# A recommendation tower: the first chunk's rows of twelve small tables from one-hot products

## The edit

The one-hot products now cover all 512 samples instead of 384, so a product fills the whole bank, and a comparison has 1,536 elements a partition in place of 1,152. The gathers of chunk 0 for the twelve tables are gone, and so are their groups: 16 groups are left of 19, 60 gathers of 72. Every fill now waits for the last table. The order of the steps is rewritten, with a group after each table, and VectorE, not ScalarE, copies the groups that lie between the tables.

```diff
@@ -32,7 +32,7 @@
 
 
 ORDER = (
-    "wwwwgwwgwwgwwgwwgwwgwwgwffwgfgwwgfwwgwpwgffffpgTg1g2ffffp3TggT1g2g3ffffp1T21323"
+    "wwgwwgwwgwwgwwgwwgwwgwwgwwgwwgwwgwwg" "ffffpgffffpgT1gffffpg2T31ffffp2T31T21323"
 )
 STEPS = {"w": "whole", "g": "group", "f": "fill", "p": "pack", "T": "tiles", "1": "layer1", "2": "layer2",
          "3": "layer3"}
@@ -69,8 +69,7 @@
     TG = 4
 
     GROUPS = [(c, first, min(first + TG, NF)) for c in range(CHUNKS)
-              for first in range(WHOLE if c else 0, NF, TG)]
-    B1 = B - P
+              for first in range(WHOLE, NF, TG)]
     ROWBUFS = 2
     TABLEBUFS = 5
     LAYERS_AFTER = 7
@@ -125,18 +124,18 @@
         def sem(name):
             return ctx.enter_context(nc.semaphore(name))
 
-        ids_sb = sb("ids_sb", [P, NF + (CHUNKS - 1) * NG], I32)
+        ids_sb = sb("ids_sb", [P, CHUNKS * NG], I32)
         ident = sb("ident", [P, P])
-        rows = sb("rows", [P, ROWBUFS, NF, P])
+        rows = sb("rows", [P, ROWBUFS, NG, P])
         rows_t = sb("rows_t", [P, CHUNKS, P, NF])
-        ids_wide = sb("ids_wide", [TP, TABLEBUFS, B1], I32)
+        ids_wide = sb("ids_wide", [TP, TABLEBUFS, B], I32)
         row_no = sb("row_no", [TP, BLOCKS])
         minus_row_no = sb("minus_row_no", [TP, BLOCKS])
-        distance = sb("distance", [TP, ACT_BLOCKS, B1])
+        distance = sb("distance", [TP, ACT_BLOCKS, B])
         table_sb = sb("table_sb", [TP, TABLEBUFS, BLOCKS * P])
         table_hi = sb("table_hi", [TP, PARTBUFS, BLOCKS * P], F32R)
         table_lo = sb("table_lo", [TP, PARTBUFS, BLOCKS * P], F32R)
-        onehot = sb("onehot", [TP, PARTBUFS, BLOCKS, B1], F32R)
+        onehot = sb("onehot", [TP, PARTBUFS, BLOCKS, B], F32R)
         prods = sb("prods", [P, NF, NQ])
         packed = sb("packed", [P, CHUNKS, NPACKED])
         packed_t = sb("packed_t", [P, KT, P])
@@ -233,7 +232,7 @@
 
         def dve_turns(n):
 
-            return n > turn_at["whole", WHOLE - 1] and (len(turns) - n) % 2 == 1
+            return turns[n][0] == "group" and (n < turn_at["whole", WHOLE - 1] or (len(turns) - n) % 2 == 1)
 
         def wait_turns(eng, n):
 
@@ -269,7 +268,7 @@
                     sp.wait_ge(dve_onehot, 2 * (k - TABLEBUFS + 1))
                     sp.wait_ge(distance_made, ACT_BLOCKS * (k - TABLEBUFS + 1))
                 sp.dma_start(ids_wide[:, k % TABLEBUFS, :],
-                             ids_whole[k:k + 1, :].to_broadcast([TP, B1])).then_inc(ids_wide_in[k], 16)
+                             ids_whole[k:k + 1, :].to_broadcast([TP, B])).then_inc(ids_wide_in[k], 16)
                 sp.dma_start(table_sb[:, k % TABLEBUFS, :],
                              tables[k].rearrange("(p b) d -> p (b d)", b=BLOCKS)).then_inc(table_in[k], 16)
                 if k == LAYERS_AFTER:
@@ -302,7 +301,7 @@
                                                  if c1 == c - ROWBUFS and first1 < end))
                 for slot in range(first, end):
                     nc.gpsimd.indirect_dma_start(
-                        out=rows[:, c % ROWBUFS, slot, :], out_offset=None, in_=tables[slot][:, :],
+                        out=rows[:, c % ROWBUFS, slot - WHOLE, :], out_offset=None, in_=tables[slot][:, :],
                         in_offset=bass.IndirectOffsetOnAxis(ap=ids_sb[:, column:column + 1], axis=0)
                     ).then_inc(gathered[n], 16)
                     column += 1
@@ -329,7 +328,7 @@
                             else:
                                 pe.wait_ge(act_onehot, k + 1)
                         last = nc.tensor.matmul(
-                            ps[:].rearrange("d a b -> d (a b)")[:, 0:B1],
+                            ps[:].rearrange("d a b -> d (a b)")[:, 0:B],
                             part[:, k % PARTBUFS, b * P:(b + 1) * P], onehot[:, k % PARTBUFS, b, :],
                             start=(b == HALVES[0][0] and part is table_hi),
                             stop=(b == HALVES[1][-1] and part is table_lo))
@@ -341,17 +340,14 @@
                 ps = turn_bank(turn_at["group", n])
                 pe.wait_ge(gathered[n], 16 * (end - first))
                 for slot in range(first, end):
-                    last = nc.tensor.transpose(ps[:, slot - first, :], rows[:, c % ROWBUFS, slot, :], ident[:])
+                    last = nc.tensor.transpose(ps[:, slot - first, :], rows[:, c % ROWBUFS, slot - WHOLE, :], ident[:])
                 last.then_inc(turned, 1)
 
             def fill(x):
                 c, f = x
                 if f == 0:
 
-                    needed = [turn_at["group", n] for n in groups_of(c)]
-                    if c > 0:
-                        needed.append(turn_at["whole", WHOLE - 1])
-                    wait_turns(pe, max(needed))
+                    wait_turns(pe, max([turn_at["group", n] for n in groups_of(c)] + [turn_at["whole", WHOLE - 1]]))
                 bank_free(pe, "fill", x)
                 for k in range(FILLG):
                     m = FILLG * f + k
@@ -504,7 +500,7 @@
                 dve.wait_ge(ids_wide_in[k], 16)
 
                 blocks = HALVES[h][:-1]
-                shape = [TP, len(blocks), B1]
+                shape = [TP, len(blocks), B]
                 nc.vector.tensor_tensor(
                     onehot[:, k % PARTBUFS, blocks[0]:blocks[-1] + 1, :],
                     ids_wide[:, k % TABLEBUFS, :].unsqueeze(1).to_broadcast(shape),
@@ -543,8 +539,8 @@
                     onehots(k + AHEAD)
                 if h == 1:
                     act.wait_ge(product_done, 2 * (k + 1))
-                    nc.scalar.copy(rows_t[:, 1:, :, k].rearrange("d c b -> d (c b)"),
-                                   turned_ps[turn_at["whole", k] % 2][:].rearrange("d a b -> d (a b)")[:, 0:B1]
+                    nc.scalar.copy(rows_t[:, :, :, k].rearrange("d c b -> d (c b)"),
+                                   turned_ps[turn_at["whole", k] % 2][:].rearrange("d a b -> d (a b)")[:, 0:B]
                                    ).then_inc(act_turned, 1)
 
             def group(n):
@@ -652,8 +648,8 @@
     w1[:n_dense] = a["W_top1"][n_rows - n_dense:]
     arrays = {
         "dense": a["dense_ctx"],
-        "ids": np.ascontiguousarray(np.concatenate([ids[0]] + [ids[c][:, WHOLE:] for c in range(1, B // P)], axis=1)),
-        "ids_whole": np.ascontiguousarray(ids[1:, :, :WHOLE].transpose(2, 0, 1).reshape(WHOLE, B - P)),
+        "ids": np.ascontiguousarray(np.concatenate([ids[c][:, WHOLE:] for c in range(B // P)], axis=1)),
+        "ids_whole": np.ascontiguousarray(ids[:, :, :WHOLE].transpose(2, 0, 1).reshape(WHOLE, B)),
         "w1": w1, "w2": a["W_top2"],
         "w3": np.ascontiguousarray(a["W_top3"].reshape(-1, P).T),
         "b1": np.ascontiguousarray(a["b_top1"].reshape(-1, P).T),
```

## The program it belongs to

```python
e = jnp.stack([tbl_0[ids[:, 0]], tbl_1[ids[:, 1]], ..., tbl_26[ids[:, 26]]], axis=1)   # (512, 27, 128)
dot = jnp.einsum('bnd,bmd->bnm', e, e)
z = dot.reshape(512, 27 * 27)[:, [i * 27 + j for j in range(1, 27) for i in range(j)]]
h = jnp.concatenate([z, dense_ctx], axis=1)               # (512, 367)
h = jnp.maximum(h @ W_top1 + b_top1, 0.0)                 # (512, 512)
h = jnp.maximum(h @ W_top2 + b_top2, 0.0)                 # (512, 256)
y = h @ W_top3                                            # (512, 1)
```

## Baseline

| | before |
|---|---|
| time, median of 3 runs | 119.47 us (119.23 to 121.96) |
| the profiled execution's own time | 118.63 us |
| its span | 116.8 us |
| busy TensorE (PE) | 86.2 us, 74% |
| busy VectorE (DVE) | 63.3 us, 54% |
| busy ScalarE (ACT) | 66.8 us, 57% |
| busy GpSimd (POOL) | 72.1 us, 62% |
| chain that ended last | POOL 59%, issue 21%, PE 12%, DMA 4% |
| moved by DMA | 14.98 MB, mean 128 GB/s |

### Profiler output for the unedited kernel

The page is one execution under the profiler, slowest core; times in us unless marked ns, Lnnn a source line. Parts: engine busy times, 40 slices in busy tenths (PEclk is TensorE's granted clock), DMA queues, the critical chain, the costliest instruction groups (busy, mean ns, idle before and its releaser), DMA issues.

```text
span 116.8 us, 3455 instructions
## 1 busy us (share of the span) xinstructions
PE 86.2 (74%) x1476; PEld 77.9 (67%) x1476; DVE 63.3 (54%) x95; ACT 66.8 (57%) x141; POOL 72.1 (62%) x79
## 2 busy tenths in 40 slices
PE   0019984997987797997789854399956985579992
PEld 0029974986886695886779533399745873579970
DVE  3099999949889989946650025114116312334220
ACT  5099999699999999579634514122207160125120
POOL 2777876777777777777777777777777760000000
PEclk9999999599999999999999999859999999999999
DMA  2999999999989321122112122112212120000000
GB/s 41 218 368 381 380 380 302 308 358 322 357 299 205 136 67 45 51 51 66 46 48 73 45 51 67 51 45 67 51 51 66 46 51 22 6 6 0 0 0 6
DMA packets 7809, 14.98 MB, mean 128 GB/s; under 512 B 2673, under 2 KB 4721, under 8 KB 7794
## 3 DMA queue, kind: packets, MB, share of 16 engines
q1 hardware_dynamic: 5490, 10.04, 27.1%
q0 software_dynamic: 2304, 4.72, 14.2%
HBM read 14.75 MB, written 0.00 MB: 126 GB/s over the span
## 4 chain that ended last, share of the span: by engine, by line
POOL 59%; issue 21%; PE 12%; DMA 4%; POOLq 1%; DVE 1%; ACT 0%; DVEq 0%; ACTq 0%
POOL rows L304 59%; PE turned_ps L386 2%; DMA rows<-in_tbl,ids_sb 2%; PE prod_ps L360 2%; PE turned_ps L398 2%; DMA ids_sb<-in_ids 2%; PE mlp_ps_dve L386 1%; PE mlp_ps_act L386 1%; POOLq L118 1%; PE mlp_ps_dve L406 1%; PE mlp_ps_dve L398 1%; PE mlp_ps_act L398 1%; PE turned_ps L406 1%; DVE prods L421 0%; PE turned_ps L344 0%
## 5 line engine op out<-in xcount | busy, mean ns | idle before, releaser
L304 POOL DMA_INDIRECT rows<-in_tbl,ids_sb x72 | 71.3, 990 | 22.9 <-issue 21.6
L331 PE MATMUL turned_ps<-onehot,table_hi 128*128 128x384 f32 x96 | 23.9, 374 | 14.4 <-ACT table_hi L560 8.2
L508 DVE TENSOR_TENSOR onehot<-ids_wide,flipped_ps 128x1152 fp32r<-128x1152 int32 x24 | 31.4, 1347 | 3.7 <-DMA ids_wide<-in_ids_whole 3.7
L331 PEld LDWEIGHTS turned_ps<-onehot,table_hi 128*128 128x128 f32 x96 | 18.0, 206 | 16.5 <-ACT rows_t L546 8.3
L331 PE MATMUL turned_ps<-onehot,table_lo 128*128 128x384 f32 x96 | 22.6, 360 | 0.0
L331 PEld LDWEIGHTS turned_ps<-onehot,table_lo 128*128 128x128 f32 x96 | 18.7, 205 | 0.1
L344 PE MATMUL turned_ps<-ident,rows 128*128 128x128 f32 x72 | 11.9, 289 | 8.4 <-DMA rows<-in_tbl,ids_sb 8.2
L500 DVE TENSOR_TENSOR table_lo<-table_sb,table_hi 128x1024 fp32r<-128x1024 f32 x12 | 14.7, 1228 | 5.0 <-ACT table_hi L560 5.0
L360 PE MATMUL prod_ps<-rows_t 128*26 128x26 f32 x1024 | 13.1, 191 | 5.3 <-issue 4.5
L360 PEld LDWEIGHTS prod_ps<-rows_t 128*26 128x26 f32 x1024 | 10.9, 103 | 8.1 <-issue 7.2
L344 PEld LDWEIGHTS turned_ps<-ident,rows 128*128 128x128 f32 x72 | 8.9, 147 | 10.2 <-issue 9.5
(11 more groups left out here) (44 smaller groups left out, 60.1 us busy)
## 6 DMA issues: line engine op xcount, KB each, us to landing
table_sb<-in_tbl SPq DMA_DIRECT2D x12, 512.0 KB, 7.0
ids_wide<-in_ids_whole SPq DMA_DIRECT2D x12, 192.0 KB, 6.3
rows<-in_tbl,ids_sb POOLq DMA_INDIRECT x72, 3.4
w_sb<-in_w SPq DMA_DIRECT2D x1, 768.0 KB, 8.8
w_sb<-in_w SPq DMA_DIRECT2D x1, 512.0 KB, 9.0
ids_sb<-in_ids SPq DMA_DIRECT2D x1, 36.0 KB, 1.8
packed<-in_dense SPq DMA_DIRECT2D x1, 32.0 KB, 8.8
w_sb<-in_w SPq DMA_DIRECT2D x1, 1.0 KB, 9.0
```

Source lines behind the costliest of these rows:

```text
L304: nc.gpsimd.indirect_dma_start(out=rows[:, c % ROWBUFS, slot, :], out_offset=None, in_=tables[slot][:, :], in_offset=bass.IndirectOffsetOn ...
L331: last = nc.tensor.matmul(ps[:].rearrange("d a b -> d (a b)")[:, 0:B1], part[:, k % PARTBUFS, b * P:(b + 1) * P], onehot[:, k % PARTBUFS, ...
L508: nc.vector.tensor_tensor(onehot[:, k % PARTBUFS, blocks[0]:blocks[-1] + 1, :], ids_wide[:, k % TABLEBUFS, :].unsqueeze(1).to_broadcast(sh ...
```

## Timing with the edit

Change in run time: +10.6%.

| | before | after |
|---|---|---|
| time, median of 10 runs | 119.58 us (118.83 to 121.96) | 133.84 us (131.59 to 134.54) |
| ratio, 95% interval | 1 | 1.106 [1.101, 1.112] |
| last table product ends (profile) | 64.6 us | 73.3 us |
| from there to the end of the span | 52.2 us | 61.0 us |
| span of the profiled execution | 116.8 us | 134.3 us |

The kernel became about 12.7 us slower (0.1064 of 119.58 us). The profiled execution of after was a slow one (136.12 us of its own); the runs that the ratio compares have spans of 129.2 to 130.6 us, which would leave some 56 to 57 us behind the last table product if it ended at 73.3 us in them too.

The account below looks back on a forecast made before the run. VectorE was to bound the table stage, with TensorE's last table product near 67 us; 48 us behind it gave a span of 115 us, and 2 to 2.7 us above the span gave 117.6 us, range 114.0 to 121.5.

Parts of the forecast that it names:

- The gathers leave the path, the last rows landing near 82 us: GpSimd's gathers: 12 fewer, 15.5 us less of GpSimd, so the last rows land near 82 us and the chain moves on.
- VectorE bounds the table stage at 5.15 us a table and ends near 65 us: Table stage: VectorE's two comparisons 3.4 us, low part 1.15, group copy 0.6; from near 5 us, last comparison near 65.
- TensorE's last product near 67: End of the table stage: TensorE's last table product near 67 us, after VectorE's last comparison near 65; before, 64.6 us.
- near 5 us: Table stage: TensorE's product (3.5 us) and ScalarE's copy of its bank follow each other, near 5 us a table.
- That is 48 us: Behind the last table product: 48 us, down from 52.2 us before, with the first chunk's fills now included.
- 52.2 - 8 - 2 + 5.2: Behind the last table product: 52.2 us before, less 8 gather waits and slow clock, about 2 group transposes, plus 5.2 fills.
- the slow clock: Behind the last table product: slow clock and gather waits together were taken off at 8 us.
- the bad case of 122.5 us: Table stage: if engines wait for each other and a table takes 5.6 us, it ends 5 us later; kernel 122.5 us.

## Looking back

### Why the prediction was wrong

Forecast were 117.6 us, within 114.0 to 121.5; measured were 133.84 us in the median, 1.106 times before. **The main cause: the change took work from GpSimd, whose last gather instruction now ends 22 us before TensorE turns its rows (79.5 and 101.3 us), and gave it to TensorE, which then set the end. A table takes TensorE 5.20 us at 512 columns instead of 4.14 at 384, and the first chunk's fills (its products between features), which had run between the tables, now run behind them.** Runs that undid these two show it; they leave out the first chunk's rows of the twelve tables, or take a constant tile for its rows, at the same number and shape of its small products. With the width alone put back the kernel took 1.030 times before; with the fills alone put back between the tables, 1.048; with both put back, 1.053, as TensorE then stood 4.0 us for a group of gathered rows that the order put ahead of the next fills; and with that group moved behind them, 121.99 us against 120.02 us for before beside it. How much each of the two costs by itself stays open, for their gains do not add.

- *The gathers leave the path, the last rows landing near 82 us.* Right: 60 gathers, the last begun at 78.5 us, no wait of TensorE for rows. But no more could be gained than the 8.2 us that TensorE stood for rows before, and not the 15.5 us taken from GpSimd; the rest of GpSimd's time ran beside work that TensorE had to do anyway.
- *VectorE bounds the table stage at 5.15 us a table and ends near 65 us.* Its own sum was right: 3.4 for two comparisons, 1.14 for the low part, 0.6 for the copy, end at 64.5 us. But it was not the bound. With its group copies given back to ScalarE it idled 0.6 us a table, and the table still took 5.19 us.
- ***"TensorE's last product near 67"*: this step failed first.** It took TensorE to be at VectorE's heels. VectorE works two tables ahead, so when it ended its last comparison at 64.5 us TensorE was only beginning the eleventh of twelve tables. The end of the stage is TensorE's own: its second table began at 17.3 us, and eleven of 5.2 us, less the 1.3 us of transposes and waiting behind the last, bring it to 73.3 us, not 67. The cycle is product (3.9 us from start to end), then ScalarE's copy of that bank (1.17 us), then the next product in the same bank. The prediction had this cycle, at "near 5 us" a table, and a table of 5.6 us as the way to lose, at 122.5 us; but it took the cycle as an equal to VectorE's 5.15, not as what adds up from TensorE's own start.
- ***"That is 48 us"* for what follows the last table product: mis-sized, and the second failure.** (Its terms, 52.2 - 8 - 2 + 5.2, add up to 47.4.) It was 61.0 us in the profile of the kernel after, and 55.0 in that of a kernel that differs only in that ScalarE copies the groups again. The gather waits did go. But the waits inside the fills, for nothing that the profile shows, grew from 4.5 us to 10.1 in the first and 8.0 in the second of these profiles (6.1 of them in the fills, 1.9 in the products of a layer right behind them). So the fills of chunks 0 and 1, counted at 5.2 us for the first and within the 52.2 for the second, where they had taken 5.1, took 13.7 us together with a group in the first. And the slow clock, taken off as if it were gone, came back: the granted TensorE clock was 0.83 of full over those 61.0 us and 0.91 over the 55.0, against 0.97 over the 52.2 before. With the first chunk's fills back between the tables 48.1 us remained: just the prediction's figure, but without the fills that it had counted in.
- *The range.* Its upper end, 121.5 us, and the bad case of 122.5 us left room for one error of 4 to 5 us. Two came together, 6.3 us in the end of the stage (73.3 in place of 67) and 7 or more behind it.

### What to carry to other kernels

An engine that ends the chain of waits may still be hiding others: ask how long the next engine really stands for it (8.2 us here), not how much of its work goes (15.5 us), for only the first can be won. When one engine feeds another several steps ahead, price the consumer from its own start and its own cycle, bank copies included, and not from the feeder's end. Work that fills gaps in a stage is cheap there (1.9 us for 3.7 us of products here) and costs full price, or more (7 us here), once it must wait for the stage to end.

### What the runs showed of the hardware

**Dense small products stop at fixed distances.** In the fills TensorE stops, mostly for 0.9 to 2.5 us, "for nothing that the profile shows", in the middle of a fill, where the program has no wait. In the kernel after, 128 products lie between two stops (from 84.08 to 87.53 us in its timeline), and with each its weight load, 256 instructions. In the run that gave the group copies back to ScalarE, whose program for TensorE is 21 instructions shorter at the same number of products, the last stop left the fills and came one product into the next layer, 10 products later than in after, as its timeline shows:

```profile
106.07 2.87 PE L356 MATMUL prod_ps<-rows_t 128*26 128x26 f32 x256
108.87 0.38 PE L394 MATMUL mlp_ps_dve<-h_sb,w_sb 128*128 128x128 f32 x1
111.11 0.94 PE L394 MATMUL mlp_ps_dve<-h_sb,w_sb 128*128 128x128 f32 x7 [1.86 <-issue]
```

So the stop belongs to a place in the instruction stream, not to a step. Counting all of TensorE's records (weight loads, products and waits) in the traces of all eight kernels confirms it: every stop of this kind that is longer than 0.5 us stands behind record 961, 1,217, 1,473, 1,985, 2,241, 2,497 or 2,753 (give or take two), which lie 256 or a multiple of it apart. The Trainium skill, in "Runtime: NRT & Kernel Launch", section "Instruction fetch mechanics", says that instructions are refilled in blocks of 256 and that crossing a block is mostly hidden. The distance of 256 agrees. "Mostly hidden" holds among the products of 512 columns, where no such stop shows, and in the run with the first chunk's fills put back between such tables, where 128 small products ran in 1.9 us; it does not hold where fills follow each other, nor in the runs with fills between tables of 384 columns, where a stop of 0.9 and 1.3 us came right behind 128 small products. That the stops are waits for instructions is the likely reading, and no run tried another.

**A stretch at the lower clock follows the first fills behind the tables.** In the profile of after TensorE is there at about half clock (granted clock 0.53 from 88 to 96 us, and 0.55 again from 113 to 124 us), the lower of its two levels, 1.2 of 2.4 GHz; the 12 + 12 products of a layer took 4.9 us there (91.1 to 96.0) and 2.8 us at full clock (105.4 to 108.3). With the first chunk's fills between the tables the clock over all that follows was 0.96, though it fell for a shorter while in the same layer (0.71 from 84.8 to 90.0 us). What TensorE did ahead of the first stretch in after was small products with the stops above, and a wait of 1.2 us; whether one of these brings the clock down was not tried.
